# Expert numbers in loop-carried registers, weights split inside the graph loop, and two products of neighbouring tiles in alternating thirds

**Profile.** How to read it: one execution, slowest core, us unless ns; L and a number is a source line. 1 busy time by engine, 2 the same in 40 slices (tenths; PEclk the granted TensorE clock), 3 DMA queues, 4 the chain that set the end, 5 groups by cost and what they waited for, 6 DMA issues and landing times.

```text
span 1417.7 us, 38627 instructions
## 1 busy us (share of the span) xinstructions
PE 1181.0 (83%) x11076; PEld 948.2 (67%) x11077; DVE 1037.1 (73%) x3691; ACT 716.2 (51%) x1574; POOL 787.5 (56%) x755
## 2 busy tenths in 40 slices
PE   4999999999999999999776338888788778888785
PEld 3777777777777777777555237777677767777774
DVE  4588888888888888888988526676666657776664
ACT  4555565555556555555442225455445445555443
POOL 4166565655656566565878613555544435555544
PEclk8999999999999999999888668999889989999987
DMA  3062121211212121121323965444444254434341
GB/s 104 14 181 71 45 75 43 69 55 57 69 46 71 47 65 63 48 72 45 80 69 77 218 143 103 95 96 109 105 97 95 66 110 106 108 99 104 102 105 53
DMA packets 221425, 119.75 MB, mean 84 GB/s; under 512 B 126983, under 2 KB 210546, under 8 KB 221234
## 3 DMA queue, kind: packets, MB, share of 16 engines
q1 hardware_dynamic: 202034, 74.72, 22.6%
q0 software_dynamic: 19328, 44.22, 9.8%
HBM read 41.86 MB, written 53.68 MB: 67 GB/s over the span
## 4 chain that ended last, share of the span: by engine, by line
PE 51%; issue 20%; DVE 13%; POOL 7%; DMA 4%; SPq 3%; ACT 2%; DVEq 0%; POOLq 0%; ACTq 0%
PE bank L1159 6%; PE bank L1160 6%; PE bank L1161 6%; PE bank L1365 5%; PE bank L1366 5%; PE bank L1367 5%; PE bank L1273 2%; PE bank L1385 2%; PE bank L1386 2%; PE bank L1387 2%; POOL out_dram L710 2%; POOL joined L710 2%; DMA joined<-arena 2%; DVE arena L931 1%; DVE arena L860 1%
## 5 line engine op out<-in xcount | busy, mean ns | idle before, releaser
L815 ACT ACTIVATE arena<-bank 128x256 f32<-128x256 f32 x426 | 163.5, 384 | 300.5 <-PE bank L1367 295.5
L1100 DVE SCALAR_TENSOR_TENSOR arena<-bank,arena 128x256 f32<-128x256 f32 x426 | 179.1, 420 | 184.1 <-ACT arena L815 183.6
L1161 PE MATMUL bank<-h1space,gwl 128*128 128x244 f16 (+5 forms) x960 | 239.8, 259 | 0.0
L1160 PE MATMUL bank<-h1space,gwh 128*128 128x244 f16 (+5 forms) x960 | 239.8, 259 | 0.0
L710 POOL DMA_INDIRECT joined<-arena x142 | 141.2, 994 | 174.4 <-DVE arena L1131 129.6
L1159 PE MATMUL bank<-h1space,gwh 128*128 128x244 f16 (+5 forms) x960 | 237.1, 259 | 0.0
L1365 PE MATMUL bank<-arena,w1h 128*128 128x256 f16 x426 | 124.4, 292 | 119.9 <-issue 85.5
L710 POOL DMA_INDIRECT out_dram<-arena x142 | 138.8, 977 | 140.2 <-DVE arena L1131 78.7
L820 ACT ACTIVATE arena<-arena 128x256 f16<-128x256 f32 x426 | 174.0, 408 | 10.4 <-DVE arena L1100 8.2
L1106 DVE TENSOR_TENSOR arena<-arena 128x256 f16<-128x256 f32 x426 | 177.2, 416 | 2.3 <-ACT arena L820 2.3
L1385 PE MATMUL bank<-w2h,arena 128*128 x852 | 156.1, 223 | 7.1 <-DVE arena L1131 5.4
(11 more groups left out here) (224 smaller groups left out, 3248.0 us busy)
## 6 DMA issues: line engine op xcount, KB each, us to landing
arena<-routed_first SPq DMA_DIRECT2D x71, 132.0 KB
arena<-joined SPq DMA_DIRECT2D x71, 130.0 KB
xring<-in_x_dram SPq DMA_DIRECT2D x32, 256.0 KB, 2.9
arena<-in_adj_dram SPq DMA_DIRECT2D x32, 256.0 KB, 3.2
routed_first<-filler SPq DMA_DIRECT2D x9, 260.0 KB, 4.7
joined<-arena POOLq DMA_INDIRECT x142, 2.6
out_dram<-arena POOLq DMA_INDIRECT x142, 2.4
raw<-in_L_ffn_w_dram SPq DMA_DIRECT2D x4, 512.0 KB
```

The costliest lines, as they stand in the source:

```text
L1100: dve.scalar_tensor_tensor(out=hid[c], in0=h3_of(st, off, c), scalar=1.0 / WS, in1=act1[c], op0=ALU.mult, op1=ALU.mult).then_inc(hid_ready, 1)
L1160: pe.matmul(o, gwh[:, wt, :], xl, start=False, stop=False)
L1161: return pe.matmul(o, gwl[:, wt, :], xh, start=False, stop=last)
```

**Old kernel.**

| | before |
|---|---|
| median of 3 runs | 1420.28 us (1417.05 to 1423.87) |
| profiled execution: its own time | 1419.53 us |
| profiled execution: span | 1417.7 us |
| mean granted TensorE clock | 0.926 |
| TensorE busy, share of the span | 1181.0 us, 83% |
| VectorE | 1037.1 us, 73% |
| GpSimd | 787.5 us, 56% |
| ScalarE | 716.2 us, 51% |
| DMA traffic | 119.75 MB, mean 84 GB/s |

**Reference program.**

```python
# graph layer, per graph: LayerNorm, two convolutions (1 and 17 taps) with batch norms,
# a message product with A = exp(-dist) * adj, and a gated update
x_in = concat([x_conv, x_nmp]);  gi = x_in @ w_ih.T + b_ih;  gh = x @ w_hh.T + b_hh
x = x + (1 - z) * tanh(gi_n + r * gh_n) + z * xn

# expert layer, on LayerNorm(x), all 16384 nodes
probs = softmax(flat @ router_w.T);  topk_probs, topk_idx = top_k(probs, 2)
h = silu(flat @ w1[e].T) * (flat @ w3[e].T)      # 341 hidden values
y = h @ w2[e].T
out = x + sum over the two experts of gate * y
```

**Modification.** TensorE keeps four registers, loads the number of the next tile's expert in each tile, after the second third, and reads it from there. A third of the tile's first product is followed by a third of the last tile's second product. In the graph stage, ScalarE and GpSimd split 384 of the 9216 weight columns in each of the steps 4 to 27, where GpSimd's scaling goes to ScalarE; stores and transposing loads of the three matrices follow in the steps 28 to 31. SyncE issues the fills for the second choice one for each of the tiles 0 to 7, not all at tile 4, and loads their rows before the first tile.

```diff
@@ -66,15 +66,13 @@
 
 
         xring = sb("xring", [P, LANES, GB, P])
-        raw = sb("raw", [P, 2 * NE * EC * P + NE * EC * HC])
         gwh = sb("gwh", [P, GNW, P], F16)
         gwl = sb("gwl", [P, GNW, P], F16)
-        w1h = sb("w1h", [P, NE * EC * HC], F16)
-        w1l = sb("w1l", [P, NE * EC * HC], F16)
-        w3h = sb("w3h", [P, NE * EC * HC], F16)
-        w3l = sb("w3l", [P, NE * EC * HC], F16)
-        w2h = sb("w2h", [P, NE * EC * P], F16)
-        w2l = sb("w2l", [P, NE * EC * P], F16)
+        EW = NE * EC * HC
+        raw = sb("raw", [P, 3 * EW])
+        wh = sb("wh", [P, 3 * EW], F16)
+        wl = sb("wl", [P, 3 * EW], F16)
+        (w1h, w3h, w2h), (w1l, w3l, w2l) = [[a[:, n * EW:(n + 1) * EW] for n in range(3)] for a in (wh, wl)]
         ident = sb("ident", [P, P])
         tri = sb("tri", [P, P], F16)
         ones = sb("ones", [P, P], F16)
@@ -289,7 +287,9 @@
         expert_lo = sem("expert_weights_low")
         expert_stored = sem("expert_weights_stored")
         expert_landed = sem("expert_weights_landed")
-        experts = [(raw_w.rearrange("p t c -> p (t c)"), hi, lo) for raw_w, hi, lo in ((w1raw, w1h, w1l), (w3raw, w3h, w3l), (w2raw, w2h, w2l))]
+        assert 3 * EW % (NG - 8) == 0
+        EWS = 3 * EW // (NG - 8)
+        EWB = 4
 
         ctxb = ctx.enter_context(nc.Block())
         block = ctxb
@@ -509,29 +509,30 @@
                             sp.dma_start(rv[0:hk, :, k, :],
                                          src[:, k * HC:k * HC + hk, :].rearrange("e h c -> h e c")).then_inc(s_raw, 16)
                     sp.dma_start(w2raw[:, :, 0:H], w2.rearrange("e c h -> c e h")).then_inc(s_raw, 16)
-                if at_end(st, -1):
-
-                    for n, (_, hi, lo) in enumerate(experts):
-                        sp.wait_ge(expert_hi, n + 1)
-                        sp.wait_ge(expert_lo, n + 1)
-                        for half_w, to in ((hi, staged[2 * n]), (lo, staged[2 * n + 1])):
-                            sp.dma_start(to.rearrange("(t p) c -> p t c", p=P), half_w[:, :].rearrange("p (t c) -> p t c", c=P)).then_inc(expert_stored, 16)
-                    sp.wait_ge(expert_stored, 6 * 16)
-                    for n, (_, hi, lo) in enumerate(experts):
-                        for half_w, src in ((hi, staged[2 * n]), (lo, staged[2 * n + 1])):
-                            sp.dma_start_transpose(half_w[:, :].unsqueeze(1), src).then_inc(expert_landed, 16)
+                for n in range(3):
+                    halves = [(a[:, n * EW:(n + 1) * EW], staged[2 * n + h]) for h, a in enumerate((wh, wl))]
+                    if at_end(st, n - 4):
+                        sp.wait_ge(expert_hi, NG - 8)
+                        sp.wait_ge(expert_lo, NG - 8)
+                        for half_w, to in halves:
+                            sp.dma_start(to.rearrange("(t p) c -> p t c", p=P), half_w.rearrange("p (t c) -> p t c", c=P)).then_inc(expert_stored, 16)
+                    if at_end(st, n - 3):
+                        sp.wait_ge(expert_stored, (n + 1) * 2 * 16)
+                        for half_w, src in halves:
+                            sp.dma_start_transpose(half_w.unsqueeze(1), src).then_inc(expert_landed, 16)
 
             gnn_loop(sp, body)
 
 
 
             sp.wait_ge(fill_row_ready, 1)
-            def fill_all(k):
+            def fill_rows(k):
                 _, at = nc.values_load_multi_w_load_instructions(fill_row[0:1, k, :], engines=[mybir.EngineType.SP], min_val=0, max_val=XROWS - TW)
-                for e in range(NE):
-                    fill(k, at[e])
-
-            fill_all(0)
+                return at
+
+            for row in fill_rows(0):
+                fill(0, row)
+            row_second = fill_rows(1)
             sp.wait_ge(routed_landed, 1)
             sp.wait_ge(fill_landed[0], (NE + 1) * 16)
             sp.wait_ge(table_ready, 1)
@@ -553,8 +554,8 @@
             def tile_body(st):
                 if st.opens:
                     load_rows(st)
-                if st.bounded and st.g() == TT:
-                    fill_all(1)
+                if st.bounded and st.g() < NE:
+                    fill(1, row_second[st.g()])
                 if st.bounded and st.g() == NT:
                     sp.wait_ge(fill_landed[1], (NE + 1) * 2 * 16)
                 if st.has(0):
@@ -671,12 +672,10 @@
                     r16 = rows[st.lane(-1, LANES)][:, :, XN:ROW].bitcast(F16)
                     after(pool, xn2h_ready, g(-1) + 1)
                     pool.tensor_tensor(r16[:, :, P:2 * P], xn2, r16[:, :, 0:P], ALU.subtract).then_inc(xn2l_ready, 1)
-                for n, (raw_w, hi, lo) in enumerate(experts):
-                    if at_end(st, n - 4):
-                        pool.wait_ge(expert_hi, n + 1)
-                        pool.tensor_scalar(raw_w, raw_w, WS, None, ALU.mult).then_inc(expert_zero, 1)
-                        pool.wait_ge(expert_zero, n + 4)
-                        pool.tensor_tensor(lo[:, :], raw_w, hi[:, :], ALU.subtract).then_inc(expert_lo, 1)
+                if not st.bounded:
+                    part = bass.ds((g() - EWB) * EWS, EWS)
+                    after_apart(pool, expert_hi, g() - EWB + 1)
+                    pool.tensor_tensor(wl[:, part], raw[:, part], wh[:, part], ALU.subtract).then_inc(expert_lo, 1)
 
             body(Step(0, -2, True, NG, LANES))
 
@@ -794,10 +793,12 @@
                 if st.has(-1):
                     after(act, rows_ready, g(-1) + 1)
                     act.activation(rows[st.lane(-1, LANES)][:, :, XN:ROW].bitcast(F16)[:, :, 0:P], xn2, ACT.Copy).then_inc(xn2h_ready, 1)
-                for n, (raw_w, hi, lo) in enumerate(experts):
-                    if at_end(st, n - 4):
-                        act.wait_ge(s_raw, 16 * 7)
-                        act.activation(hi[:, :], raw_w, ACT.Copy, scale=WS).then_inc(expert_hi, 1)
+                if not st.bounded:
+                    part = bass.ds((g() - EWB) * EWS, EWS)
+                    act.activation(wh[:, part], raw[:, part], ACT.Copy, scale=WS)
+                    act.activation(raw[:, part], raw[:, part], ACT.Copy, scale=WS).then_inc(expert_hi, 1)
+                if at_end(st, 3 - NG):
+                    act.wait_ge(s_raw, 16 * 7)
                 if st.has(-1):
                     after(act, lshift_ready, g(-1) + 1)
                     act.activation(lexp, lshift, ACT.Exp).then_inc(lexp_ready, 1)
@@ -1341,51 +1342,57 @@
             pe.wait_ge(table_ready, 1)
 
             exps = tile_exp.rearrange("p k t -> p (k t)")
-            held = {}
-
-            def load_experts(st):
-
-                lead = 1 if st.has(-1) else 0
-                _, held["experts"] = nc.values_load_multi_w_load_instructions(
-                    exps[0:1, bass.ds(st.g(-lead), lead + st.left())], engines=[mybir.EngineType.PE], min_val=0, max_val=NE - 1)
-                held["at"] = lead - st.par
+            regs = [nc.alloc_register(mybir.EngineType.PE, f"tile_expert{r}") for r in range(4)]
+
+            def load_expert(st, off):
+
+                pe.reg_load(regs[(st.par + off) % 4], exps[0:1, bass.ds(st.g(off), 1)])
 
             def expert_of(st, off):
-                return held["experts"][held["at"] + st.par + off]
-
-            def chunk(st, c):
+                return pe.snap(regs[(st.par + off) % 4], min_val=0, max_val=NE - 1)
+
+            def chunk(st, c, e):
 
                 q = st.lane(0, TT)
                 if c == 0:
                     after(pe, tT_landed[q], (st.turn(0, TT) + 1) * 16)
                 after(pe, hid_ready, st.g(-2) * EC + c + 1)
                 xh, xl = tT[q][:, 0, :], tT[q][:, 1, :]
-                at = bass.ds(expert_of(st, 0) * (EC * HC) + c * HC, HC)
+                at = bass.ds(e * (EC * HC) + c * HC, HC)
                 for hi, lo, o in ((w1h, w1l, h1_of(st, 0, c)), (w3h, w3l, h3_of(st, 0, c))):
                     pe.matmul(o, hi[:, at], xh, start=True, stop=False)
                     pe.matmul(o, hi[:, at], xl, start=False, stop=False)
                     ins = pe.matmul(o, lo[:, at], xh, start=False, stop=True)
                 ins.then_inc(h13_ps, 1)
 
+            def result(st, c, e):
+
+                s = st.side(-1)
+                if c == 0:
+                    after(pe, yo_ready, st.g(-3) + 1)
+                after(pe, hidl_ready, st.g(-1) * EC + c + 1)
+                at = bass.ds(e * (EC * P) + c * P, P)
+                for b in range(GT):
+                    o = bank[6 + s][:, b * P:(b + 1) * P]
+                    cols = slice(b * P, (b + 1) * P)
+                    pe.matmul(o, hidh[s][c][:, cols], w2h[:, at], start=c == 0 and b == 0, stop=False)
+                    pe.matmul(o, hidh[s][c][:, cols], w2l[:, at], start=False, stop=False)
+                    ins = pe.matmul(o, hidl[s][c][:, cols], w2h[:, at], start=False, stop=c == EC - 1 and b == GT - 1)
+                if c == EC - 1:
+                    ins.then_inc(y_ps, 1)
+
             def tile_body(st):
```

(30 more changed lines are left out.)

**After the run.** The edit cost 2.9% of the run time.

The changed kernel takes 1461.45 us (median of 4 runs, 1460.89 to 1462.22) against 1420.13 us before: a ratio of 1.029, 95% interval 1.0265 to 1.0315. It is slower by 41 us, where 1316 us was predicted.

A forecast was written before the change was run, and what follows sets the result against it. TensorE alone was taken to set the tile stage's pace, held up once in each eight tiles. 1420 - 55 (loads) - 9 (fills) - 32 (weight split) = 1324 us, less 8 for the alternation: 1316 us, range 1280 to 1356.

The forecast's parts named there:

- the last term of its sum: Tile stage: alternating thirds of the two products supplies ScalarE and VectorE evenly instead of in bursts, 8 us back.
- The pauses for loading expert numbers: Tile stage: about 16 pauses of 7.5 us, lower clock included, 120 us; net 55 us back after what stays.
- a loop jump: Tile stage, start of each eight tiles: the loop's jump stays, an estimated 2 us of 5.1, 30 us in all.
- the load once a tile: Tile stage: one register load a tile costs about 0.15 us where the queue doesn't cover it, 20 us.
- Another engine near TensorE's pace: Tile stage: VectorE and the scatters on GpSimd come near TensorE's pace, 15 us off the gain.
- The fills spread over eight tiles and not issued in one block: Ahead of the first tiles: SyncE's 16 fills, spread over eight tiles, delay tile 4 less, 9 us back.
- The split of weights inside the graph stage and not at its end: Graph stage: three whole-matrix splits cost 38 us; short pieces in gaps are allowed 6 us; net 32 us back.
- The way to a slower end: Tile stage: a load draining TensorE every tile, 0.57 us plus 1.5 us of low clock, kernel 1553 us; slower 0.03.

**Why the prediction was wrong.**

It foresaw 1316 us and the kernel took 1461.45 us. The step that failed is the last term of its sum, that alternating the thirds of the two products gives ScalarE and VectorE an even supply and is worth 8 us. The alternation costs 167 us: with it undone and all else of the change kept, the kernel took 1294.66 us. The whole change adds up from the runs: the split of the weights and the spread fills bring 39 us, the expert numbers loaded once a tile 86 us, and the alternation takes 167 us, so 1420 - 39 - 86 + 167 = 1462 us.

The cause is a wait that the alternation moved. The second product of tile t-1 writes the same bank of PSUM, the memory that takes TensorE's results, as that of tile t-3, and must wait until VectorE has read tile t-3 out. Before, this wait stood behind all three thirds of the next first product, and now it stands behind one. VectorE does the read-out behind its work on the last third of tile t-1, so a fixed chain runs from the last matmul of a first product to the next second product's start. In the changed kernel that matmul ends at 1036.42 us, the read-out at 1038.22, and TensorE starts at 1038.47: 2.05 us. The question is how much other work TensorE has meanwhile, and the trace before tells it. TensorE, from the first matmul behind a last third on (L1385 to L1387 are the second product, L1365 to L1367 the first):

```profile
1039.24 0.22 PE L1385 MATMUL bank<-w2h,arena 128*128 x1
...
1040.24 0.27 PE L1365 MATMUL bank<-arena,w1h 128*128 128x256 f16 x1
...
1042.10 0.27 PE L1367 MATMUL bank<-arena,w3l 128*128 128x256 f16 x1
1042.21 0.22 PE L1385 MATMUL bank<-w2h,arena 128*128 x1
```

and VectorE, its read-out (L1131) behind the subtraction for the second third (L1106):

```profile
1040.22 0.41 DVE L1106 TENSOR_TENSOR arena<-arena 128x256 f16<-128x256 f32 x1
1040.55 0.15 DVE L1126 TENSOR_TENSOR arena<-arena,trash 128x2 int32<-128x2 int32 x1
1040.62 0.60 DVE L1131 SCALAR_TENSOR_TENSOR arena<-bank,arena 128x128 f32<-128x128 f32 x2
```

A second product took 1.00 us (1039.24 to 1040.24), a first one 1.97 us (1040.24 to 1042.21), 2.97 us together, and all of that lay between the last third and the next second product. The read-out ended at 1041.22 and could have let TensorE start 0.24 us later, at 1041.46: 0.75 us ahead of 1042.21. In the alternating order only a third of either lies between, 0.99 us, so 1.98 us of cover are lost where 0.75 were spare: a stall of 1.98 - 0.75 = 1.23 us. The trace after has 1.34 - 0.11 = 1.23 us. The chain itself is as long in both kernels, 2.22 us from the first matmul behind the last third to the earliest start of the next second product (1039.24 to 1041.46 before, 1036.25 to 1038.47 after); only its cover changed. This sum could be had from the profile before. The prediction has no term for a wait between the two products, and the 5.4 us of that wait in the whole tile stage before say nothing of how little slack it had.

That it is this wait, and not the alternation in itself, the chip showed: with the alternation kept and VectorE's read-out moved ahead of its second third's work, the kernel took 1295.92 us, and the read-out was gone from TensorE's waits. The alternation put alone into the kernel before made it 1564.55 us, from 1420.09 us. The Trainium skill, page "PSUM — Partial Sum Buffer", section "Engine vs sequencer instructions", says that VectorE's queue is strictly first in, first out, and that matmuls start and complete in program order; this trace, with a read-out of an old tile queued behind new work and all matmuls queued behind that, agrees with both.

The other points, one by one.

- The pauses for loading expert numbers, a batch of nine loads at the head of each eight tiles, 120 us by the prediction, of which a loop jump (30) and the load once a tile (20) would stay. The mechanism held and the gain was larger. With batched loads put back, and without the alternation, the kernel took 1380.71 us, against 1294.66 us with a load a tile: 86 us, where those three terms make 70. Neither price of what stays had a row behind it: the loop's edge costs about 1.0 us with the tile's own load in it, half of the 2 us written, and a load about 0.15 us as written, which was a lucky guess.
- Another engine near TensorE's pace, 15 us. Without the alternation the read-out still held TensorE up 6.3 us in 7 tiles, and TensorE was 97% busy between 850 and 1000 us. The term was too high: after the 15 us the prediction had 55 us for the loads, where 86 were measured.
- The fills spread over eight tiles and not issued in one block, 9 us. With the split weights and spread fills alone, TensorE's waits for tile data in the first pass, beyond the one for the first tile, fell from 11.8 to 5.8 us, and the tile stage was 4.2 us shorter. The mechanism holds as far as the waits show it, and 9 us was too much.
- The split of weights inside the graph stage and not at its end, 38 us less 6. The first tile came 34.5 to 36.0 us earlier in the traces. The 6 us allowed for the pieces inside the loop were about 2. Size and mechanism held.
- The way to a slower end, a load that drains TensorE in each tile and pulls the clock down, was not what happened: a load costs 0.15 us in most tiles in the old order and about 0.25 us in the alternating one, not 0.57, and the mean granted clock rose from 0.926 to 0.972. The kernel did get slower, to which the prediction gave a chance of 0.03, but by another way than the one it named.

Without its last term the prediction stood at 1324 us, and the change without the alternation measured 1294.66 us: the loads brought 31 us more than foreseen, the weights and fills together 2 us less. So the other terms erred by 29.3 us the other way, and the alternation by 174.8 us (a gain of 8 written, a loss of 166.8 measured), which makes the miss of 145.5 us.

**What to carry to other kernels.**

When products of neighbouring tiles are interleaved, list the waits that move with each matmul and compare the slack that each had (here 0.75 us) with the cover that the new order takes away (1.98 us): a wait of 5.4 us in a whole run may owe that to the order alone. If one tightens, look first at the order of the engine that releases it; one read-out moved up by a few lines was worth 166 us. The numbers that this loop needs from memory were cheaper read one at a time among queued matmuls than in a batch at the head of the loop, which stopped TensorE for 5 us each eight tiles: 86 us in all.

**What the runs showed of the hardware.**

A register load among matmuls shows as one longer spacing. In the changed kernel without the alternation, spacings of 0.22 to 0.30 us stand in most tiles where 0.11 is usual, 0.15 us or so more; in a few tiles nothing shows. With the alternation the median of these spacings is 0.35 us. At the loop's edge, each eight tiles, two spacings grow, in the trace without the alternation between 1126.30 and 1126.98 and between 1128.19 and 1128.73. That is about 1.0 us in all, with the tile's own load in the second, where the pause in the kernel before, with its batch of nine loads, took 5.1 us:

```profile
1126.30 0.22 PE L1380 MATMUL bank<-wh,arena 128*128 x1
1126.98 0.28 PE L1363 MATMUL bank<-arena,wh 128*128 128x256 f16 x1 [0.47 <-issue]
...
1128.19 0.27 PE L1365 MATMUL bank<-arena,wl 128*128 128x256 f16 x1
1128.73 0.28 PE L1363 MATMUL bank<-arena,wh 128*128 128x256 f16 x1 [0.27 <-issue]
```

The clock didn't mind short waits. In the changed kernel TensorE stood still for about 1.07 us in each 4.56 us, and in a stretch of 150 us it was granted the full clock (2.4 GHz) throughout. The row has start, end and length, then the busy us (instructions) of TensorE's matmuls, its weight loads, VectorE, ScalarE and GpSimd, then the granted clock, the DMA share and GB/s:

```profile
850.00:1000.00 150.00, 112.51 (x1183) 88.54 (x1184) 90.96 (x294) 67.11 (x196) 64.16 (x66) 1.00 0.38 86
```

The Trainium skill, page "TensorE: Matmul & The Clock Gate", section "A second HAM failure mode: psum-queue depth-cycling", tells of a kernel whose short idle times between groups of matmuls made the clock swing between its two levels. The section gives no length of these idle times. This trace doesn't bear it out for waits of 1.07 us: no such swing is in this stretch. The pauses of 5 us before were followed by the lower level (1.2 GHz): behind the one that ended at 1029.10 us, matmuls of 256 columns started 0.21 us apart up to 1032.70, and 0.11 us apart from 1034.31 on. So a busier-looking clock is no sign of a faster kernel: the mean rose from 0.926 to 0.972 and the time by 2.9%.
